# Attention masking of the reciprocal sums, moved from VectorE to GpSimd

**Profiler page.** How to read it: one execution, slowest core, us unless ns; L and a number is a source line. 1 busy time by engine, 2 the same in 40 slices (tenths; PEclk the granted TensorE clock), 3 DMA queues, 4 the chain that set the end, 5 groups by cost and what they waited for, 6 DMA issues and landing times.

```text
span 822.4 us, 13270 instructions
## 1 busy us (share of the span) xinstructions
PE 756.0 (92%) x3669; PEld 567.2 (69%) x3670; DVE 609.7 (74%) x1117; ACT 425.2 (52%) x841; POOL 282.8 (34%) x290
## 2 busy tenths in 40 slices
PE   6889898899899947999999999999999998779996
PEld 5666776563356426888888888888888643737774
DVE  7898878996647307999999999899998336344577
ACT  3444112431533117888888878888888325432340
POOL 2312101001410067766665666666620005421120
PEclk9899999999999968999999999999999999569998
DMA  9532305004001967755566565556532000000001
GB/s 242 185 107 86 110 1 204 1 1 141 27 0 45 352 151 163 150 126 113 126 124 119 114 127 117 119 115 132 114 73 77 1 1 20 1 0 1 0 0 51
DMA packets 41674, 74.73 MB, mean 91 GB/s; under 512 B 12723, under 2 KB 17227, under 8 KB 41262
## 3 DMA queue, kind: packets, MB, share of 16 engines
q0 software_dynamic: 18352, 46.24, 25.4%
q1 hardware_dynamic: 23294, 28.13, 10.7%
HBM read 66.75 MB, written 7.60 MB: 90 GB/s over the span
## 4 chain that ended last, share of the span: by engine, by line
PE 76%; DVE 14%; ACT 4%; issue 3%; DMA 1%; POOL 1%; DVEq 0%; ACTq 0%; SPq 0%; POOLq 0%
PE banks L705 10%; PE banks L981 7%; PE banks L970 7%; PE banks L969 7%; PE banks L968 7%; PE banks L734 4%; PE banks L711 4%; PE banks L713 4%; PE banks L712 4%; PE banks L997 4%; PE banks L946 3%; PE banks L963 2%; PE banks L952 2%; PE banks L951 2%; DVE smx L1255 2%
## 5 line engine op out<-in xcount | busy, mean ns | idle before, releaser
L401 POOL DMA_INDIRECT WA<-dst_table,idx_now x68 | 113.7, 1672 | 25.2 <-issue 20.4
L970 PE MATMUL banks<-w_hi,h_lo 128*128 128x512 f32 x272 | 107.6, 395 | 0.0
L969 PE MATMUL banks<-w_lo,h_hi 128*128 128x512 f32 x272 | 107.5, 395 | 0.0
L968 PE MATMUL banks<-w_hi,h_hi 128*128 128x512 f32 x272 | 107.4, 395 | 0.0
L392 POOL DMA_INDIRECT WA<-src_table,idx_now x68 | 73.2, 1077 | 36.9 <-POOL idx_now L388 26.4
L981 PEld LDWEIGHTS banks<-oh,mB 128*128 128x128 f32 x600 | 77.3, 191 | 7.7 <-issue 1.9
L981 PE MATMUL banks<-oh,mB 128*128 x600 | 74.3, 269 | 0.9 <-issue 0.9
L1383 DVE SCALAR_TENSOR_TENSOR mB<-uB,banks 128x512 f32<-128x512 f32 x68 | 46.7, 687 | 23.4 <-ACT uB L612 22.5
L610 ACT ACTIVATE uB<-uB 128x512 f32<-128x512 f32 x68 | 43.1, 634 | 34.8 <-DVE uB L1405 34.2
L607 ACT ACTIVATE eA<-banks 128x512 f32<-128x512 f32 x68 | 40.6, 597 | 38.4 <-PE banks L952 37.9
L969 PEld LDWEIGHTS banks<-w_lo,h_hi 128*128 128x128 f32 x272 | 51.1, 188 | 12.2
(11 more groups left out here) (258 smaller groups left out, 1811.9 us busy)
## 6 DMA issues: line engine op xcount, KB each, us to landing
WA<-in_L_gnn_W SPq DMA_DIRECT2D x6, 1024.0 KB, 6.9
eaT<-eaT_dram SPq DMA_DIRECT2D x34, 128.0 KB, 2.2
WA<-in_L_gnn_W POOLq DMA_DIRECT2D x4, 1024.0 KB, 10.2
eaT_dram<-eaT_out SPq DMA_DIRECT2D x3, 1280.0 KB, 4.5
WA<-in_L_gnn_Ws SPq DMA_DIRECT2D x3, 1024.0 KB, 14.7
WA<-in_edge_attr SPq DMA_DIRECT2D x2, 768.0 KB, 10.7
WA<-src_table,idx_now POOLq DMA_INDIRECT x68
WA<-dst_table,idx_now POOLq DMA_INDIRECT x68
```

The source lines that it names most:

```text
L401: eng.indirect_dma_start(out=G[:, 2 * k + j, :], out_offset=None, in_=dst_table, in_offset=bass.IndirectOffsetOnAxis(ap=idx_now[:, k, 2 + ...
L968: eng.matmul(to, hi, w2_hi[:, c, :], start=False, stop=False)
L969: eng.matmul(to, hi, w2_lo[:, c, :], start=False, stop=False)
L970: mm = eng.matmul(to, lo, w2_hi[:, c, :], start=False, stop=(c == NT - 1))
```

**Starting point.**

| what | value |
|---|---|
| time, median of 3 (lowest to highest) | 826.65 us (826.14 to 827.51) |
| the profiled execution: time, span | 824.23 us, 822.4 us |
| PE busy | 756.0 us, 92% |
| DVE busy | 609.7 us, 74% |
| ACT busy | 425.2 us, 52% |
| POOL busy | 282.8 us, 34% |
| the eight blocks, by the timeline | about 112 to 188 us |
| busy of 7.00 us, from 168 to 175 us | PE 7.00, DVE 6.70, ACT 2.86, POOL 0.00 |

**Reference program.**

```python
q = (x @ Wq + bq).reshape(N, H, HEAD)
k = (x @ Wk + bk).reshape(N, H, HEAD)
v = (x @ Wv + bv).reshape(N, H, HEAD)
scores = jnp.einsum('nhd,mhd->nhm', q, k) / np.sqrt(HEAD)
adj = jnp.zeros((N, N), jnp.float32).at[edge_index[0], edge_index[1]].set(1.0)
scores = jnp.where(adj[:, None, :] == 0, -1000000000.0, scores)
attn = jax.nn.softmax(scores, axis=1)          # N = 512, H = 8, HEAD = 64
attn_out = jnp.einsum('nhm,mhd->nhd', attn, v).reshape(N, D_OUT)
```

**Modification.** The multiplication of the reciprocal sums with the mask is taken out of VectorE's `weights` and stands in GpSimd's program, as a loop over the eight blocks. GpSimd reaches the loop behind its loads of Wo and W1, and the loop stands ahead of its wait for the end of the attention. The shapes, the types, the buffers and the semaphores are those of before.

```diff
@@ gpsimd, after the loads of Wo and W1 @@
+            eng.wait_ge(s["mask_ready"], NT)
+            for u in range(2 * NT):
+                half, m, k = u // NT, u % NT, u % 2
+                eng.wait_ge(s["s_rec"], u + 1)
+                eng.tensor_tensor(ssm[:, k, :], ssm[:, k, :], mask[:, m, half * HALF:(half + 1) * HALF], ALU.mult
+                                  ).then_inc(s["s_masked"], 1)
+
             eng.wait_ge(s["att_ready"], 2 * NT)
@@ vector @@
             def weights(u):
-                half, m, k = u // NT, u % NT, u % 2
-                eng.wait_ge(s["s_rec"], u + 1)
-                eng.tensor_tensor(ssm[:, k, :], ssm[:, k, :], mask[:, m, half * HALF:(half + 1) * HALF], ALU.mult
-                                  ).then_inc(s["s_masked"], 1)
+                k = u % 2
                 eng.wait_ge(s["s_masked"], u + 1)
                 eng.tensor_tensor(S3[u % 3], S3[u % 3], ssm[:, k, :].unsqueeze(1).to_broadcast([P, HEADS, HALF]), ALU.mult
                                   ).then_inc(s["att_ready"], 1)
```

**Predicted.** A chain of maximum, subtraction on TensorE, exponential and sums was taken to set the pace. Exposed products in three blocks add 0.8 + 0.4 + 0.45 = 1.65 us to 826.65, giving 828.3 us, range 826.8 to 830.2 us.

**Outcome.** Run time stayed within half a per cent, up by 0.28%.

The changed kernel takes 827.18 us (median of 16 executions; 824.65 to 828.22), the kernel before, run beside it, 824.43 us (16; 822.95 to 827.51). The ratio on record is 1.0028, with a 95% interval of 1.0017 to 1.0038: slower by 2.3 us (1.4 to 3.1). The two medians alone would give 2.75 us. The executions profiled took 824.23 us before and 825.78 us after.

The account below looks back on a forecast made before the run.

Parts of the forecast that it names:

- Steady blocks give nothing: In the steady blocks, taking 0.42 us from VectorE only lengthens its wait for the exponential, from 0.19 to about 0.6 us.
- GpSimd's price: GpSimd's multiplication for 128x256 takes an estimated 0.75 to 0.95 us with the handover, against 0.42 on VectorE.
- The first and the fifth block: First: product behind GpSimd's load issues, 0.8 us later; fifth: longer product exposed after the reciprocal, 0.4 us.
- The last block: VectorE already waited 0.93 us, and the last product with v waits for the weights: another 0.45 us.
- The sum and the band: Lateness of 1.65 us carried to the end by TensorE; chances 0.08 faster, 0.44 within 0.2%, 0.48 slower.
- Memory shared by the two engines: VectorE's maximum or sums may slow while GpSimd uses the same memory; 0.2 us in each of eight blocks gives 829.9 us.

**Why the prediction came out as it did.**

**The main cause.** Of the 2.3 us measured, 1.21 us are explained. The change makes the attention that much longer (57.04 us instead of 55.83, from VectorE's first product for the pairs without an edge to the start of the last product with v), since GpSimd's product is exposed where nothing hides it. The largest part, 0.77 us, is its place in GpSimd's program: in the first block it stands behind three issues of loads and ends at 133.42 us, where VectorE had its own at 132.59. The longer product adds 0.37 us in the fifth block. With only this one product put ahead of the loads, and of GpSimd's wait for the last v ahead of them, the attention took 55.85 us, and the kernel as long as before (ratio 0.9991, 0.9977 to 1.0006). The product is then hidden, and the 0.4 us that VectorE is spared in the first block pay for the fifth.

**Steady blocks give nothing: right.** The forecast said that the chain of maximum, subtraction, exponential and sums sets their pace, and that VectorE would only wait longer, about 0.6 us instead of 0.19. It waits 0.65 us. With GpSimd masking only five steady blocks the attention took 55.83 us, as before. With the product left out altogether it was 0.68 us shorter, although that frees VectorE of 3.3 us: its busy share of 96% (6.70 of 7.00 us, from 168 to 175 us) was no sign that all its work set the pace. Its maximum and its sums are part of the chain; masking and weighting there only fill the wait for the exponential.

**GpSimd's price: right.** The estimate was 0.75 to 0.95 us with the handover, half of a 1.50 us row and something on top. The product takes 0.72 to 0.78 us; in the fifth block 0.85 us lie between the reciprocal's end (163.03 us) and the weighting (163.88), where VectorE needed 0.49 (162.20 to 162.69). The Trainium skill, page "GPSIMD Engine Reference", section "Engine selection", calls an elementwise operation with two inputs about twice as slow on GpSimd; here it is 0.73 against 0.42 us, 1.7 times.

**The first and the fifth block: right.** Forecast were 0.8 and 0.4 us. After the first block, the next block's sums start at 135.66 instead of 134.84 us, and 0.05 us of that came in with the execution: 0.77 us. From 160.31 to 168.41 us, maximum to maximum over the fifth block, it is 8.10 us instead of 7.73: 0.37 us.

**The last block: the step that failed.** Forecast were 0.45 us, since VectorE waits there for the reciprocal and the last product with v waits for the weights. It measured 0.07 us (1.21 less 0.77 and 0.37). The wait of VectorE was taken for a wait of the path, but TensorE was busy. Before the change the weights were ready at 185.91 us, and TensorE was at eight other products (line 705) until it started the last product with v at 186.25 us; those 0.34 us were free:

```profile
182.62 3.70 PE L705 MATMUL banks<-WA,hT 128*128 128x512 f32 x8
...
183.62 2.29 DVE L1246 TENSOR_TENSOR WA<-WA,ssm 128x2048 f32<-128x2048 f32 x1
...
186.25 1.95 PE L841 MATMUL banks<-WA,v 128*64 128x256 f32 x16
```

After it the weights are ready at 187.45 us, and TensorE starts the product at 187.51 us: the two meet.

**The sum and the band.** The forecast was 1.65 us of lateness, carried to the end one for one: a ratio of 1.0020, on the very edge between "no difference" and "slower", with a slight lean to slower. Measured are 1.0028 (1.0017 to 1.0038) and, in a second comparison, 1.0019 (1.0006 to 1.0031); both intervals span that edge. The direction was right. That the size came near was luck, since two errors worked against each other: with the last block at its true size the sum is 1.21 us, a ratio of 1.0015, inside the second interval and just under the first, and the other 1.1 us of the 2.3 have no term in the forecast. The base was also uncertain: the first three executions of the kernel before gave a median of 826.65 us, from which the forecast started, and sixteen, these three among them, gave 824.43, a difference as large as the effect. The 827.18 us lie in the stated range of 826.8 to 830.2 us, but only 0.5 us above the base that the forecast used.

**What stays open.** Whether the change costs more than the 1.2 us of the attention. The two profiles begin to differ by more at 209 us, where TensorE has waited for a layer normalization and its granted clock is at the lower level, 1.2 of 2.4 GHz, for a while. The product behind this gap starts at 211.15 us after and at 209.54 us before. The 8 us from there, after (first) and before (second); the number behind the last engine is the granted clock:

```profile
211.10:219.10 8.00, 7.95 (x13) 3.44 (x14) 3.24 (x7) 2.05 (x4) 0.00 (x0) 0.67 0.21 49
```

```profile
209.50:217.50 8.00, 7.96 (x15) 3.50 (x16) 4.48 (x8) 2.86 (x5) 0.51 (x1) 0.79 0.20 56
```

The lag of the changed kernel grows there by 1.2 us, from 1.26 to 2.49 us. In a second profile of the changed kernel the clock of these 8 us was 0.62. But with GpSimd masking only the first, the fifth and the last block, as late out of the attention, it was 0.79, with a ratio of 1.0026; with the kernel before made late by 6.04 us, and with the product left out, it was 1.00. Nor does this lag last. It is 2.5 us until about 636 us and 0.87 us at 670 us, after the kernel before had a slower stretch of its own (granted clock 0.76 from 655 to 662 us, the changed kernel 1.00), and the two profiled executions end 1.55 us apart. So the clock behind the attention moves the time by one to two microseconds in either direction, and these profiles do not tell whether it does so by chance or follows from the change.

**Memory shared by the two engines: no cost seen.** The forecast named a slower maximum or slower sums, 0.2 us in each block, as the way to a worse time. GpSimd's product runs under the maximum in five blocks, and the maximum takes 2.28 us in all of them, as before. The Trainium skill, page "SBUF — State Buffer", section "Who interferes with whom", says that a reduction on VectorE never contends with GpSimd on this chip; the trace agrees. The sums never ran beside GpSimd's product, so nothing is shown for them.

**What to carry to other kernels.**

Where an engine is busy 96% of a stretch, part of its work may only fill a wait: look for the bracket ahead of the instruction that goes on with the chain, and if it names another engine, moving away the work just ahead of it buys idle time. Work moved to an idle engine inherits that engine's queue: look at what the engine issues or waits for just ahead of it, loads too, and put the first piece ahead of them. And take each exposed wait to the engine that carries the path: one that ends inside another engine's busy time costs only what sticks out.

**What the runs showed of the hardware.**

A late VectorE can cost TensorE its clock. In the kernel before with nine more products on VectorE in the first block, 4.10 us of delay, TensorE waited 4.00 us for the weighting of the first block, and then ran the same 16 products with v in 3.68 us instead of 1.95. Its timeline, and the stretches around it with the granted clock behind the last engine:

```profile
139.76 3.68 PE L841 MATMUL banks<-WA,v 128*64 128x256 f32 x16 [4.00 <-DVE WA L1250]
```

```profile
134.00:138.00 4.00, 1.76 (x16) 1.23 (x14) 3.73 (x9) 0.00 (x0) 0.00 (x0) 1.00 1.00 361
138.00:142.00 4.00, 2.24 (x12) 1.30 (x14) 3.93 (x5) 0.00 (x0) 0.00 (x0) 0.59 1.03 398
142.00:146.00 4.00, 4.00 (x15) 2.62 (x12) 3.97 (x4) 0.83 (x2) 0.00 (x0) 0.55 0.35 130
146.00:150.00 4.00, 4.00 (x27) 3.00 (x25) 1.97 (x2) 1.94 (x2) 0.00 (x0) 1.00 0.00 0
```

The clock was at its lower level for most of 138 to 146 us, and the block took 9.30 us from maximum to maximum (141.94 to 151.24) where the changed kernel takes 7.39 (137.99 to 145.38): 1.9 us on top of the delay. The 1.2 us of lateness by the change itself had no such price inside the attention: there the longest wait of this kind was 0.64 us and the granted clock stayed at 1.00.

One thing isn't explained. VectorE's four products for the pairs without an edge took 1.83 us before and 2.38 us in both kernels, three profiles, in which GpSimd masks the first block behind its loads. It was 1.84 us where GpSimd masks later blocks only, and 1.87 us where it masks the first block ahead of its loads. It cost nothing, since VectorE then waited another 0.60 us for GpSimd. The Trainium skill, page "SBUF — State Buffer", section "Who interferes with whom", says that such an operation (`tensor_scalar`) can contend with GpSimd. By the records the two overlap for only 0.2 us, and no run here tells which held which.
